# Odd column blocks as split products, layer norms with VectorE's statistics instructions, high parts stored in one piece

**Trace summary.** One profiled execution on the slowest core, in us unless ns is written; L12 is line 12 of the kernel. 1 busy time (PEld: TensorE's weight loads), 2 busy tenths in 40 slices (PEclk: granted clock), 3 DMA queues, 4 the chain that ended last, 5 costly groups with the idle time before them and its releaser, 6 DMA issues.

```text
span 1791.2 us, 17027 instructions
## 1 busy us (share of the span) xinstructions
PE 1677.7 (94%) x5312; PEld 988.4 (55%) x5312; DVE 1262.9 (71%) x1085; ACT 301.5 (17%) x401; POOL 575.2 (32%) x906
## 2 busy tenths in 40 slices
PE   5589999999999999999999999999899989999985
PEld 2234455555666677677777777775344444344442
DVE  3466767767877778788787878786667656666664
ACT  0000001111221223223233333331000000000000
POOL 0021331240340422404041423183154364444433
PEclk9799999999999999999999999999999999999998
DMA  9999999989988978978787677778999999999993
GB/s 225 207 271 282 302 266 253 262 236 256 244 238 229 241 216 220 241 190 236 203 214 209 184 201 186 194 188 230 265 262 296 285 278 290 255 291 289 263 292 85
DMA packets 483882, 428.82 MB, mean 239 GB/s; under 512 B 62224, under 2 KB 480912, under 8 KB 483792
## 3 DMA queue, kind: packets, MB, share of 16 engines
q1 hardware_dynamic: 240192, 210.08, 45.2%
q10 hardware_dynamic: 239280, 205.85, 42.9%
q0 software_dynamic: 4320, 11.80, 2.0%
HBM read 419.40 MB, written 8.13 MB: 239 GB/s over the span
## 4 chain that ended last, share of the span: by engine, by line
PE 76%; DMA 11%; ACTq 6%; DVE 2%; issue 2%; SPq 1%; POOL 1%; ACT 0%; POOLq 0%
PE acc L296 56%; PE acc_z L296 19%; DMA a_full<-adj 11%; ACTq L270 4%; PE fin L342 2%; ACTq L399 2%; DVE a_full L421 1%; SPq L270 1%; DVE a_lo L426 1%; DMA x_full<-x 1%; DVE agg L451 0%; SPq L279 0%; POOL sq L235 0%; DMA y_out<-y 0%; ACT act_out L387 0%
## 5 line engine op out<-in xcount | busy, mean ns | idle before, releaser
L421 DVE STREAM_TRANSPOSE a_full<-a_full 128x1024 f32<-128x1024 f32 (+1 forms) x800 | 969.2, 1217 | 456.9 <-DMA a_full<-adj 454.7
L296 PE MATMUL acc<-a_full,x_full 128*128 128x512 f32 x2176 | 963.5, 601 | 68.2 <-DVE a_full L421 32.5
L296 PEld LDWEIGHTS acc<-a_full,x_full 128*128 128x128 f32 x2176 | 415.5, 193 | 579.5 <-issue 510.5
L359 ACT ACTIVATE a_hi<-a_full 128x1024 fp32r<-128x1024 f32 x240 | 248.6, 1058 | 578.9 <-PE acc L296 274.7
L426 DVE TENSOR_TENSOR a_lo<-a_full,a_hi 128x1024 fp32r<-128x1024 f32 x240 | 307.7, 1282 | 50.7 <-ACT a_hi L359 49.2
L524 POOL DMA_DIRECT2D partial<-part x15 | 10.0, 666 | 633.7 <-ACT part L373 633.7
L296 PE MATMUL acc<-a_hi,x_lo 128*128 128x512 f32 x480 | 201.6, 420 | 2.3 <-ACT a_hi L359 2.3
L296 PE MATMUL acc_z<-a_lo,z_hi 128*128 128x512 f32 x480 | 193.7, 404 | 3.4 <-DVE a_lo L426 3.3
L296 PE MATMUL acc<-a_lo,x_hi 128*128 128x512 f32 x480 | 192.4, 401 | 0.0
L296 PE MATMUL acc_z<-a_hi,z_lo 128*128 128x512 f32 x480 | 192.3, 401 | 0.0
L296 PE MATMUL acc_z<-a_hi,z_hi 128*128 128x512 f32 x480 | 192.0, 400 | 0.0
(11 more groups left out here) (59 smaller groups left out, 531.2 us busy)
## 6 DMA issues: line engine op xcount, KB each, us to landing
a_full<-adj SPq DMA_DIRECT2D x1536, 128.0 KB, 5.2
a_full<-adj ACTq DMA_DIRECT2D x1536, 128.0 KB, 6.0
x_full<-x SPq DMA_DIRECT2D x64, 64.0 KB, 7.6
a_full<-adj SPq DMA_DIRECT2D x64, 64.0 KB, 3.9
a_full<-adj ACTq DMA_DIRECT2D x64, 64.0 KB, 4.3
partial<-part POOLq DMA_DIRECT2D x15, 256.0 KB, 5.8
part<-partial POOLq DMA_DIRECT2D x15, 256.0 KB, 6.3
y_out<-y POOLq DMA_DIRECT2D x60, 64.0 KB, 4.9
```

Of the source, the lines that this page charges most:

```text
L296: return nc.tensor.matmul(dst, left, right, start=start, stop=False, skip_group_check=True)
L359: nc.scalar.activation(a_hi[:, pair % NHI], pair_of(a_full, unit), ACT.Copy).then_inc(hi_done, 1)
L421: nc.vector.transpose(place, place).then_inc(turned, 1)
```

**Timings so far.**

| What | Before |
|---|---|
| median of three runs | 1793.75 us (1792.63 to 1795.8) |
| profiled execution | 1793.28 us, span 1791.2 us |
| TensorE matmul busy | 1677.7 us (94%) |
| VectorE busy | 1262.9 us (71%) |
| GpSimd busy | 575.2 us (32%) |
| ScalarE busy | 301.5 us (17%) |
| DMA | 428.82 MB, 239 GB/s over the span |
| granted TensorE clock, mean | 0.98 |

**Task.**

```python
def layernorm(x):
    return (x - mean(x)) / sqrt(var(x) + 1e-5)        # over the 128 features

s = sigmoid(w)[:, None]                               # one gate per node
g0 = s * relu((adj @ x) @ W_agg) + (1 - s) * x        # x: 8192 x 128
z = layernorm(x + g0)
g1 = relu((adj / adj.sum(axis=1, keepdims=True)) @ (z @ weight)) + 1e-4
y = layernorm(z + g1)                                 # 8192 x 128
```

**Patch.**

- Units of odd column blocks that serve one layer only are split as well and take three F32R products. Their low parts are taken by GpSimd, those of "both" units still by VectorE. In a group with a single-layer block the order of units becomes two odd, two even, two odd, two even.
- For this, x of odd blocks is split at the start (ScalarE high, GpSimd low), and z of odd blocks is no longer put together again for the second layer.
- The layer norms go from GpSimd to VectorE, which takes mean and variance by `bn_stats` and `bn_aggr`; GpSimd keeps the power -1/2, and the copies of x and z to high parts go to ScalarE.
- The high part of a unit is stored as 512 contiguous values instead of 16 strips of 32.
- Rows 8 to 15 of the first layer are loaded by the SyncE queue alone.

```diff
+POOL_AHEAD = 5
+ONE_QUEUE = 8
...
+V_AT = 11
+STATS_AT = 2
+ROOT_AT = 3
+Y_AT = 6
+HIGH_AT = 8
+LOW_AT = 9
...
+        self.two_queues = second or r < ONE_QUEUE
...
         self.both = not group.second and c < group.r
+
+        self.split = self.both or c % 2 == 1
...
-            for c in cols:
-                for t in range(UT):
-                    units.append(Unit(len(units), g, c, t, len(units) - g.first))
+            both = [not second and c < r for c in cols]
+            if len(cols) == 1 or all(both):
+                in_order = [(c, t) for c in cols for t in range(UT)]
+            else:
+
+                in_order = [(c, t) for h in range(2) for c in cols[::-1] for t in (2 * h, 2 * h + 1)]
+            for c, t in in_order:
+                units.append(Unit(len(units), g, c, t, UT * cols.index(c) + t))
...
-    split = [unit.u for unit in units if unit.both and unit.t % 2 == 0]
+
+    split = [unit.u for unit in units if unit.split and unit.t % 2 == 0]
...
-    z_order = sorted(range(NB - 1), key=lambda c: last_use[c])
+    z_order = sorted(range(0, NB, 2), key=lambda c: last_use[c])
+
+    by_dve = [units[u].both for u in split]
+    dve_lows = [sum(by_dve[:k + 1]) for k in range(len(split))]
+    pool_lows = [k + 1 - dve_lows[k] for k in range(len(split))]
...
-    loads_at = {g.first + g.units: groups[g.n + NBUF] for g in groups[:-NBUF]}
+    loads_at = {g.first + g.units: groups[g.n + NBUF] for g in groups[:-NBUF]
+                if groups[g.n + NBUF].two_queues}
...
-        a_hi = sb("a_hi", [P, NHI, STRIPS, 2 * Q], F32R)
+        a_hi = sb("a_hi", [P, NHI, 2, B], F32R)
...
@@ -218,43 +245,17 @@
             g = unit.group
             size = STRIPS * g.units * Q
             rows = a[:, g.n % NBUF, 0:size].rearrange("p (s k) -> p s k", s=STRIPS)
-            return rows[:, :, unit.at * Q:(unit.at + 2) * Q]
+            return rows[:, :, unit.at * Q:(unit.at + 2) * Q].rearrange("p s (t k) -> p t s k", t=2)
+
+        def high_of(pair):
+            return a_hi[:, pair % NHI].rearrange("p t (s k) -> p t s k", s=STRIPS)
...
-                load_half(sp, g, 0)
+                load(sp, g, (0, 1) if g.two_queues else (0, 2, 1, 3))
...
-                if not unit.both:
-                    if unit.at == 0 or t == 0:
+                if not unit.split:
+                    if t % 2 == 0:
                         pe.wait_ge(turned, UT * (g.n + 1))
-                    if j == 0 and t == 0:
-                        pe.wait_ge(x_loaded[c], 64)
-                    if g.second and t == 0:
-                        pe.wait_ge(z_ready, z_order.index(c) + 1 if c < NB - 1 else NB)
+                        if j == 0:
+                            pe.wait_ge(x_loaded[c], 64)
+                        if g.second:
+                            pe.wait_ge(z_ready, z_order.index(c) + 1)
                     product(dst, x_full[:, c, t, :], unit_of(a_full, unit), start=start
                             ).then_inc(mul_done, 1)
                     return
                 pair = split_at[u - t % 2]
-                hi = a_hi[:, pair % NHI, :, (t % 2) * Q:(t % 2 + 1) * Q]
+                hi = a_hi[:, pair % NHI, t % 2, :]
                 lo = unit_of(a_lo, unit)
-                dst_z, start_z = acc_z[:, j % 2, :], u == first_z[j]
-                if t == 0:
-                    pe.wait_ge(row_out, c + 1)
                 if t % 2 == 0:
+                    if j == 0:
+                        pe.wait_ge(x_split, c // 2 + 1)
+                    if unit.both or g.second:
+                        pe.wait_ge(row_out, c + 1)
                     pe.wait_ge(hi_done, pair + 1)
-                product(dst, x_lo[:, c, t, :], hi, start=start)
-                product(dst, x_hi[:, c, t, :], hi)
-                if start_z and j >= 3:
-                    pe.wait_ge(part_ready, j - 2)
-                product(dst_z, z_lo[:, c, t, :], hi, start=start_z)
-                product(dst_z, z_hi[:, c, t, :], hi)
+                left_hi, left_lo = (z_hi, z_lo) if g.second else (x_hi, x_lo)
+                product(dst, left_lo[:, c, t, :], hi, start=start)
+                product(dst, left_hi[:, c, t, :], hi)
+                if unit.both:
+                    dst_z, start_z = acc_z[:, j % 2, :], u == first_z[j]
+                    if start_z and j >= 3:
+                        pe.wait_ge(part_ready, j - 2)
+                    product(dst_z, z_lo[:, c, t, :], hi, start=start_z)
+                    product(dst_z, z_hi[:, c, t, :], hi)
                 if t % 2 == 0:
-                    pe.wait_ge(lo_done, pair + 1)
-                product(dst_z, z_hi[:, c, t, :], lo)
-                product(dst, x_hi[:, c, t, :], lo).then_inc(mul_done, 1)
+                    if by_dve[pair]:
+                        pe.wait_ge(dve_low, dve_lows[pair])
+                    else:
+                        pe.wait_ge(pool_low, pool_lows[pair])
+                if unit.both:
+                    product(dst_z, z_hi[:, c, t, :], lo)
+                product(dst, left_hi[:, c, t, :], lo).then_inc(mul_done, 1)
...
-                nc.scalar.activation(a_hi[:, pair % NHI], pair_of(a_full, unit), ACT.Copy
+                nc.scalar.activation(high_of(pair), pair_of(a_full, unit), ACT.Copy
                                      ).then_inc(hi_done, 1)
+
+            def high_x(c):
+                act.wait_ge(x_loaded[c], 64)
+                nc.scalar.activation(x_hi[:, c], x_full[:, c], ACT.Copy).then_inc(x_high, 1)
+
+            def high_z(j):
+                second, r = jobs[j]
+                if second:
+                    return
+                act.wait_ge(y_done, j + 1)
+                if r % 2 == 0:
+                    nc.scalar.activation(x_hi[:, r], x_full[:, r], ACT.Copy)
+                nc.scalar.activation(z_hi[:, r], y[:, :, :], ACT.Copy).then_inc(z_high, 1)
...
-                load_half(act, g, 1)
+                load(act, g, (2, 3))
...
+            high_x(1)
+            for u in range(-HI_AHEAD, END):
                 if u in loads_at:
-                    load_half(act, loads_at[u], 1)
+                    load(act, loads_at[u], (2, 3))
+                if u >= 0 and u % 8 == 0 and u // 4 + 3 < NB:
+                    high_x(u // 4 + 3)
...
                 if u + HI_AHEAD in split_at:
                     high(units[u + HI_AHEAD])
...
+                if u in sums:
+                    aggregate(sums[u])
+                if u in relus:
+                    relu(relus[u])
+                if u - HIGH_AT in norms:
+                    high_z(norms[u - HIGH_AT])
...
                 nc.vector.tensor_tensor(pair_of(a_lo, unit), pair_of(a_full, unit),
-                                        a_hi[:, pair % NHI].bitcast(F32), ALU.subtract
-                                        ).then_inc(lo_done, 1)
+                                        high_of(pair).bitcast(F32), ALU.subtract).then_inc(dve_low, 1)
...
+            count = [0]
+
+            def step(ins):
+                count[0] += 1
+                ins.then_inc(dve_step, 1)
+
+            def own_done():
+                dve.wait_ge(dve_step, count[0])
+
+            def sum_up(j):
+
+                second, r = jobs[j]
+                if j:
+                    dve.wait_ge(y_done, j)
+                there = sq[:, :, :]
+                if r % 2 == 0:
+                    there = x_full[:, r]
+                elif second:
+                    step(nc.vector.tensor_tensor(there, z_hi[:, r].bitcast(F32), z_lo[:, r].bitcast(F32),
+                                                 ALU.add))
+                else:
+                    step(nc.vector.tensor_tensor(there, x_hi[:, r].bitcast(F32), x_lo[:, r].bitcast(F32),
+                                                 ALU.add))
+                own_done()
+                dve.wait_ge(act_done, j + 1)
+                if not second:
+                    for t in range(UT):
+                        step(nc.vector.scalar_tensor_tensor(v[:, t, :], there[:, t, :], keep[:, r, t:t + 1],
+                                                            act_out[:, t, :], ALU.mult, ALU.add))
+                else:
+                    step(nc.vector.scalar_tensor_tensor(v[:, :, :], act_out[:, :, :], OUT_EPS, there,
+                                                        ALU.add, ALU.add))
+
+                    own_done()
+                    step(nc.vector.scalar_tensor_tensor(v[:, :, D - 1], act_out[:, :, D - 1], OUT_EPS,
+                                                        x1_last[:, r], ALU.add, ALU.add))
+                own_done()
+                dve.sem_inc(act_read, 1)
+
+            def moments():
+                for t in range(UT):
+                    step(nc.vector.bn_stats(stats[:, t, :], v[:, t, :]))
+                own_done()
+                for t in range(UT):
+                    step(nc.vector.bn_aggr(mean_var[:, t, :], stats[:, t, :]))
+                own_done()
```

(241 more changed lines are left out.)

17 lines of the change are left out of this document (removed).

**Outcome.** Run time went up by 7.4%.

The changed kernel takes 1924.88 us (1920.9 to 1931.58, four runs) against 1793.19 us before: a ratio of 1.0736, with a 95% interval of 1.0702 to 1.0769. The forecast was 1731 us, that is faster; it came out 132 us slower than before.

A forecast was written before the change was run, and what follows sets the result against it. TensorE was taken to bound the first layer, and TensorE with saturated DMA beside it the second. Gains of 27, 6, 17, 8 and 5 us sum to 63 us, so about 1731 us, range 1675 to 1780 us.

The forecast's parts named there:

- a gain of 33 us in the first layer: First layer: split units in rows 3 to 15 save 27 us, those in DMA-bound rows 0 to 2 save half, 6 us.
- 17 in the second: Second layer: TensorE would save 40 us, but because of transfers already in the chain only 17 us were counted.
- 8 at the end: End of the kernel: GpSimd's norm of the row before drops out, saving about 8 us by estimate.
- 5 from contiguous high parts: Products of contiguous high parts: they might get a little shorter, counted as 5 us more gain.
- The price of a unit: TensorE, 288 units in each layer: a split unit costs 0.73 us against 0.859 us single, saving 0.13 to 0.14 us.
- TensorE and DMA were taken for the bounds: First layer bound by TensorE, busy 310.83 of 316 us early; second by TensorE, 377.06 of 410 us, with DMA saturated.
- the norms fit into idle time: VectorE and ScalarE: VectorE's norms and ScalarE's copies fit into idle time, with no cost counted.
- The rival: Second layer and early rows: GpSimd bounds if a low-part pair stretches to 4 us, near 1830 us; chance of slower overall 0.12.

**Why the prediction was wrong.**

The forecast was 1731 us (1675 to 1780) and faster; the kernel took 1924.88 us. It counted a gain of 33 us in the first layer, 17 in the second, 8 at the end and 5 from contiguous high parts. Measured, the first layer lost 37 us (12 of them in its first row), the second lost 99, and the end gained 2.

**The main cause.** The split made TensorE depend on a line of four engines with short leads: transposes on VectorE, high part on ScalarE, low part on GpSimd, products. At the same time the residual sum and norm of each row (the row work) were put into VectorE's program between the transposes. Without the split of the odd blocks the kernel took 1791.63 us, as before the change (ratio 0.9999, 0.9976 to 1.0022), row work on VectorE and all. With the split but without any row work it took 1840.44 us. With both it took 1924.88 us. So of 132 us, at least 47 are the split alone with three buffers and up to 84 the two together. With a fourth buffer (and the low part of z left out to make room for it), leaving out the row work brought the split kernel from 1840.98 to 1733.51 us.

The row work did not cost more because VectorE waited more in front of it: it stood idle there for 44 us in all, and for 43 us in the kernel without the split, where it cost nothing. What grew is its length, 185 us of VectorE against 116 (without the split there are 16 sums fewer). With GpSimd's low parts left out, and all else as in the changed kernel, the row work took 126 us and the kernel 1851.09 us. How the 84 us divide between this slowing and the shorter leads, no run separates. The second layer of the kernel without the split, to be held against 431.81 us of VectorE in 638 us with it (busy us of TensorE, its weight loads, VectorE, ScalarE and GpSimd, then granted clock, DMA share and GB/s):

```profile
1238.00:1783.20 545.20, 498.55 (x1208) 224.25 (x1206) 385.20 (x555) 20.52 (x68) 62.97 (x95) 0.97 0.99 268
```

How one delay runs round the four engines in the changed kernel, from the instructions in order of time (start us, length us, engine, line and instruction, in brackets the idle time before and what ended it):

```profile
1442.16 2.36 POOL L607 TENSOR_TENSOR a_lo<-a_full,a_hi 128x1024 fp32r<-128x1024 f32 x1 [3.18 <-ACT a_hi L368]
...
1444.44 2.25 POOL L643 DMA_DIRECT2D y_out<-y  x4
...
1452.52 1.12 DVE L547 TENSOR_SCALAR y<-v,mean_var,rstd 128x128 f32<-128x128 f32 x4 [5.71 <-DMA y_out<-y]
1453.55 6.87 DVE L448 STREAM_TRANSPOSE a_full<-a_full 128x1024 f32<-128x1024 f32 x6
1454.83 1.06 ACT L368 ACTIVATE a_hi<-a_full 128x1024 fp32r<-128x1024 f32 x1 [11.80 <-DVE a_full L448]
...
1455.96 2.35 POOL L607 TENSOR_TENSOR a_lo<-a_full,a_hi 128x1024 fp32r<-128x1024 f32 x1 [5.92 <-ACT a_hi L368]
1456.03 0.47 PE L297 MATMUL acc<-a_hi,z_lo 128*128 128x512 f32 x1 [1.38 <-ACT a_hi L368]
...
1458.37 0.80 PE L297 MATMUL acc<-a_lo,z_hi 128*128 128x512 f32 x1 [1.63 <-POOL a_lo L607]
1458.96 0.63 PE L297 MATMUL acc<-a_hi,z_lo 128*128 128x512 f32 x1
```

GpSimd's low part waited 3.18 us for its high part, so the store of the last row's y behind it was issued late; VectorE had to wait 5.71 us for that store before it could write the next y, with six transposes behind it; ScalarE waited 11.80 us for these, GpSimd 5.92 us for ScalarE, and TensorE for both, 1.38 and 1.63 us. Then the products run as records of 0.63 us instead of 0.40 us, at a granted clock of 0.50 (1458.4 to 1460 us) instead of 1.00 (1456 to 1457 us). Waits of VectorE for a store are rare, two in the whole kernel, so the event shows how a delay spreads and not where most of the time went:

```profile
DVE y L547 <- DMA y_out<-y: 11.2, 2, 5.7
```

**The price of a unit was right.** The prediction took 0.859 us for a single unit and 0.73 us for a split one. In an undisturbed stretch of the changed kernel two split and two single units take 3.10 us (56.21 - 53.11 us in the first row), which is 0.70 us for a split one. Contiguous high parts helped a little: products of high parts that run without a gap start 0.231 us apart (mean), 0.238 us before, which for the 1920 of them in the units that serve both layers is 12 to 13 us by estimate, more than the 5 us of the prediction. In the time of a whole kernel it is not shown: without the odd split, but with these high parts, the time was the same as before.

**The failed step: TensorE and DMA were taken for the bounds.** The prediction let TensorE bound the first layer and TensorE and DMA the second, where it called DMA saturated at 282 GB/s; so less work on TensorE had to mean less time. But a busy share of 94% does not tell that the engines in front could go faster. The kernel before with four buffers (and the low part of z left out), and the same products, took 1721.64 us: 72 us hung on the three buffers alone. Nor were 282 GB/s the limit of DMA: in that kernel's second layer it moved 297 GB/s (columns as above):

```profile
1220.00:1705.00 485.00, 480.98 (x1208) 220.33 (x1206) 334.66 (x307) 19.26 (x66) 234.16 (x446) 0.99 1.05 297
```

With three buffers, a group's load can be issued only when the products of the third group before it are done. In the second layer one such round took 23.1 us before (mean over the groups of two blocks, from the trace): 6.3 us from the load's issue to the first transpose, 6.7 us of transposes, 2.3 us to the first product, 7.8 us of products. Making the last part shorter by 0.6 us while putting a high part (1.06 us) and a low part (2.38 us) in front of it makes the round no shorter. After the change it was 27.2 us (7.4, 7.5, 3.1 and 9.3 us). A third of these 4.1 us for each of 64 groups is some 88 us by estimate, most of the 99 us that this layer lost where the prediction counted 17 us of gain.

**The failed step: the norms fit into idle time.** The prediction let VectorE's norms and ScalarE's copies cost nothing. By the sum they fit: VectorE had 200 us free in the second layer before (539 - 339.53) and is busy for 431.81 of 638 us now. Without the split they did fit, at 1791.63 us. With it, the transposes that stand behind the norms in VectorE's program are the start of the line that TensorE waits for, and the norms cost up to 84 us there.

**The rival was looked for in the wrong place.** The prediction's strongest way to slower was that GpSimd bounds the second layer, with a time near 1830 us. It needed 4 us for GpSimd's low part; with 2.38 us it did not apply, and GpSimd was busy for 394.32 of 638 us. Taking all these low parts away still left 1851.09 us. They cost by when they come (TensorE waited 127.5 us for them in all), and by slowing VectorE: the scaling to y took 0.586 us beside them and 0.334 us without, and the sums and norms of all rows 185 us against 126 (their groups in the two traces). The Trainium skill, page "GPSIMD Engine Reference", section "8. Key points", says that GpSimd shares its SBUF interfaces with VectorE and contends with VectorE instructions that run in a 2-port perf mode or have two SBUF inputs. The traces agree for the sums, which have two inputs (a 128x512 sum of two tensors 1.17 us against 0.69), and the statistics (0.271 us) and the transposes (1.234 against 1.235 us), with one input, did not change. The scaling was slowed too; in which mode it runs, no trace here shows.

**The clock made the waits dearer.** In the second layer the mean granted clock fell from 0.97 to 0.89, with the stretches of waiting, and TensorE was busy for 499.54 us with work that took 450.79 us at 0.99 in the kernel with four buffers and no row work.

**The start.** The prediction had no term for it. The first product came at 42.4 us instead of 16.3 us: the high part of x stands in ScalarE's program behind its load issues, which end at 39.0 us. The first row ended 12 us later.

**What stays open.** Even at its best here (four buffers, no row work, 1733.51 us) the split is not faster than the kernel before with four buffers (1721.64 us). In that pair the first layer behind its first row gained 17.6 us (1092.8 against 1110.4 us) and the end 9 us, while the first row lost 21 us and the second layer lost 16 us, with 78.7 us of waits for low parts left in the whole kernel. Which order of ScalarE's and GpSimd's work would remove these was not found: a longer lead and an order of units that looked better were both slower. With three buffers a longer lead was not run, and with four the row work on VectorE was not run without the split.

**What to carry to other kernels.**

Before work is taken from an engine that is 94% busy, ask how soon its inputs could come: compare the way round the buffers (load, transposes, products) with the number of buffers times the new time per group, and add each new step at its length to that way. Work moved into the idle time of an engine that feeds the critical one is free only while what stands behind it keeps its lead: here the same row work cost nothing in front of float32 products and up to 84 us once high and low parts stood behind it. A run with that work left out shows what it costs. And waits on TensorE were paid twice here, as the granted clock fell with them (0.97 to 0.89).

**What was not expected of the hardware.**

VectorE's instructions were slowed very unevenly by GpSimd's two-input subtractions: four scalings of 128x128 took 5.18 us at one place (beside 4.72 us of low parts) and 1.12 us at another, a sum of two 128x512 tensors 4.51 us and 0.65 us, while the statistics and the transposes kept their time. F32R products read a contiguous moving operand a little faster than one in strips of 32 values: 0.231 us from start to start against 0.238 us, while the low parts, still in strips, took 0.236 us (0.238 us before).
